# Degree histogram of a GNN kernel from threshold columns, written by short one-operand compares

**Profiler page.** The page is one execution under the profiler, slowest core; times in us unless marked ns, Lnnn a source line. Parts: engine busy times, 40 slices in busy tenths (PEclk is TensorE's granted clock), DMA queues, the critical chain, the costliest instruction groups (busy, mean ns, idle before and its releaser), DMA issues.

```text
span 2750.7 us, 23236 instructions
## 1 busy us (share of the span) xinstructions
PE 1433.2 (52%) x6355; PEld 1025.0 (37%) x6355; DVE 1171.3 (43%) x3143; ACT 349.7 (13%) x531; POOL 1975.8 (72%) x1963
## 2 busy tenths in 40 slices
PE   4433333432233333233348699999995877877100
PEld 3323333432222333233235365656552544544000
DVE  7676666665555555542225421221121122122288
ACT  2100000000000000000004232332321222222010
POOL 1577777778888888877754777777777777777540
PEclk8756666665555556556659899999997888988555
DMA  7121111111111111111112422221221222212575
GB/s 203 56 85 46 48 46 47 48 45 45 34 33 41 35 32 33 32 46 51 50 38 72 129 45 46 48 48 42 59 63 16 48 48 42 48 21 48 171 258 192
DMA packets 144747, 174.50 MB, mean 63 GB/s; under 512 B 61166, under 2 KB 113656, under 8 KB 144563
## 3 DMA queue, kind: packets, MB, share of 16 engines
q0 software_dynamic: 55424, 65.19, 11.9%
q1 hardware_dynamic: 76327, 76.53, 8.9%
q10 hardware_dynamic: 12940, 32.09, 3.4%
HBM read 114.90 MB, written 59.31 MB: 63 GB/s over the span
## 4 chain that ended last, share of the span: by engine, by line
issue 34%; POOL 33%; PE 16%; DVE 12%; DMA 2%; DVEq 1%; SPq 1%; ACT 1%; POOLq 0%; ACTq 0%
POOL big_h L518 27%; PE ps L780 10%; POOL ring L462 4%; DVE big_x L1541 2%; PE ps L796 2%; DVE big_t L1129 1%; DVE ring L1056 1%; DVE big_t L1130 1%; PE ps L842 1%; DMA ring<-hp_tab,g_idx 1%; PE ps L843 1%; PE ps L859 1%; PE ps L747 1%; PE ps L788 1%; SPq L321 1%
## 5 line engine op out<-in xcount | busy, mean ns | idle before, releaser
L462 POOL DMA_INDIRECT ring<-hp_tab,g_idx x832 | 1039.2, 1249 | 246.5 <-issue 229.7
L518 POOL DMA_INDIRECT big_h<-src_tab,f_idx x800 | 765.8, 957 | 239.7 <-issue 236.2
L780 PE MATMUL ps<-ring 128*128 128x128 f32 x1664 | 382.2, 423 | 899.0 <-issue 701.7
L780 PEld LDWEIGHTS ps<-ring 128*128 128x128 f32 x1664 | 358.2, 327 | 917.8 <-issue 874.8
L897 PE MATMUL ps<-big_t,big_x 128*128 (+1 forms) x896 | 382.4, 584 | 146.2 <-ACT big_x L646 126.6
L909 PE MATMUL ps<-big_x 128*112 128x256 f32 x1792 | 440.6, 389 | 10.0 <-ACT big_x L646 10.0
L1373 DVE TENSOR_TENSOR big_h<-big_h 128x128 f32<-128x128 f32 x25 | 7.3, 292 | 796.4 <-DMA big_h<-src_tab,f_idx 796.4
L909 PEld LDWEIGHTS ps<-big_x 128*112 128x112 f32 x1792 | 304.3, 177 | 104.4 <-issue 21.4
L897 PEld LDWEIGHTS ps<-big_t,big_x 128*128 128x128 f32 x896 | 178.9, 205 | 317.6 <-issue 220.9
L1064 DVE TENSOR_TENSOR big_h<-big_h,ps 128x128 f32 x104 | 30.1, 289 | 492.3 <-PE ps L780 456.6
L1056 DVE TENSOR_SCALAR ring<-iota_row,g_cols 128x128 f32<-128x128 f32 x832 | 227.4, 367 | 5.5 <-PE ps L747 3.4
(11 more groups left out here) (288 smaller groups left out, 1146.5 us busy)
## 6 DMA issues: line engine op xcount, KB each, us to landing
y_tab<-ring ACTq DMA_DIRECT2D x14, 1792.0 KB, 7.6
big_t<-y_tab SPq DMA_DIRECT2D x9, 2048.0 KB, 10.5
ring<-hp_tab,g_idx POOLq DMA_INDIRECT x832
big_h<-src_tab,f_idx POOLq DMA_INDIRECT x800, 2.4
rec_tab<-big_h SPq DMA_DIRECT2D x25, 384.0 KB
big_x<-x SPq DMA_DIRECT2D x7, 896.0 KB, 12.1
x_tab<-big_x SPq DMA_DIRECT2D x7, 896.0 KB
big_x<-x_tab SPq DMA_DIRECT2D x1, 6272.0 KB, 22.2
```

The source lines that it names most:

```text
L462: pool.indirect_dma_start(out=g_ring[:, s, j, :], out_offset=None, in_=hp_tab, in_offset=bass.IndirectOffsetOnAxis(ap=g_idx[:, h, s * ET + ...
L518: pool.indirect_dma_start(out=rec_in[:, s, j, :], out_offset=None, in_=src_tab, in_offset=bass.IndirectOffsetOnAxis(ap=f_idx[:, s, j:j + 1 ...
L780: mm = nc.tensor.matmul(ps[:, s, 0:P], g_ring[:, s, j, :], oh_ring[:, s, j, :], start=(j == 0), stop=(j == ET - 1))
```

**Timings so far.**

| what | value |
|---|---|
| time, median of 3 runs | 2762.04 us (2753.42 to 2762.67) |
| span of the profiled execution | 2750.7 us |
| GpSimd busy | 1975.8 us (72%) |
| TensorE matmul busy | 1433.2 us (52%) |
| VectorE busy | 1171.3 us (43%) |
| gathers L462 | 832, mean 1249 ns, 1039.2 us |
| compares L1156 and L1159 | 64 each, 2286 and 1220 ns, 224.4 us |

**Reference program.**

```python
# layer 1: 106,250 edges, sorted by dst
h   = relu(layernorm(x) @ Wp.T + bp)
agg = sqrt(segment_sum(edge_weight[:, None] * (h ** 2)[src], dst))
x   = x + h @ W1.T + b1 + agg @ W2.T + b2
# layer 2: 131,072 edges, NOT sorted, nodes 0..8191
# attention over incoming edges needs, for every node,
# where its run starts and ends once the edges are sorted by destination
e     = leaky_relu(a_src[fsrc] + a_dst[fdst])
alpha = segment_softmax(e, fdst)
...
```

**Modification.** The histogram's operands become threshold columns ("is at least v") for 128 low and 50 high values, in eight chunks of 128 edge columns; each column is one `tensor_scalar` on 128 bf16 elements, 45 to a planned piece (128 + 50 columns in four pieces). TensorE takes the columns with a stride, 64 matmuls to a piece. Differences of neighbouring thresholds are taken afterwards, by one more matmul and one subtraction. The columns lie in the space of `x`, which is therefore loaded again after the last histogram matmul. The marks move ahead of the histogram, the bias behind the positions.

```diff
-HIST_CH = 16
+HT = 128
+NHT = FC // HT
+NHI = NT + 1
+HPIECE = 2
+TPIECE = 4
...
+            sp.wait_ge(hist_mm, NHT * HPIECE)
+            for g in range(NG):
+                sp.dma_start(x_all[:, g * GT:(g + 1) * GT, :],
+                             x[g * GN:(g + 1) * GN, :].rearrange("(t p) d -> p t d", p=P)).then_inc(x_again, 16)
...
             def histogram(c):
-                pe.wait_ge(hist_rdy, c + 1)
-                for t in range(HIST_CH):
-                    mm = nc.tensor.matmul(ps[:, 4, 0:64], oh_lo[:, c % 2, t, :], oh_hi[:, c % 2, t, :],
...
+                if c % HPIECE == 0:
+                    pe.wait_ge(hist_rdy, c // HPIECE + 1)
+                else:
+                    pe.wait_ge(hist_mm, c)
+                n = HT // HPIECE
+                for t in range((c % HPIECE) * n, (c % HPIECE + 1) * n):
+                    mm = nc.tensor.matmul(ps[:, 4, 0:NHI], ge_lo[:, :, t], ge_hi[:, :, t],
...
-            def histogram(c):
-                if c >= 2:
-                    dve.wait_ge(hist_mm, c - 1)
-                cols = slice(c * HIST_CH, (c + 1) * HIST_CH)
-                V.tensor_tensor(oh_lo[:, c % 2], bc(iota_bf[:, :].unsqueeze(1), [P, HIST_CH, P]),
-                                bc(lo_bf[:, cols].unsqueeze(2), [P, HIST_CH, P]), ALU.is_equal).then_inc(dv, 1)
-                chain[0] += 1
-                V.tensor_tensor(oh_hi[:, c % 2], bc(iota_bf[:, 0:64].unsqueeze(1), [P, HIST_CH, 64]),
-                                bc(hi_bf[:, cols].unsqueeze(2), [P, HIST_CH, 64]), ALU.is_equal).then_inc(hist_rdy, 1)
+            def thresholds(c, piece):
+                if piece == 0:
+                    if c:
+                        dve.wait_ge(hist_mm, HPIECE * c)
+                    else:
+                        dve.wait_ge(ln_xn, NG)
+                cols = slice(c * HT, (c + 1) * HT)
+                n = (P + NHI + TPIECE - 1) // TPIECE
+                for v in range(piece * n, min((piece + 1) * n, P + NHI)):
+                    if v < P:
+                        op = V.tensor_scalar(ge_lo[:, v, :], lo_bf[:, cols], v - 0.5, None, ALU.is_ge)
+                    else:
+                        op = V.tensor_scalar(ge_hi[:, v - P, :], hi_bf[:, cols], v - P - 0.5, None, ALU.is_ge)
+                if piece == TPIECE - 1:
+                    op.then_inc(hist_rdy, 1)
...
             def add_bias(g):
                 if g == 0:
                     dve.wait_ge(bias_in, 32)
+                    dve.wait_ge(x_again, 16 * NG)
...
-    work += [("hist", c, 0) for c in range(FC // HIST_CH)]
-    work += [("bias", g, 0) for g in range(NG)]
-    work += [("cum", 0, 0), ("marks", 0, 0)]
+    work += [("marks", 0, 0)]
+    for c in range(NHT):
+        work += [("thr", c, i) for i in range(TPIECE)] + [("hist", HPIECE * c + i, 0) for i in range(HPIECE)]
+    work += [("cum", 0, 0)] + [("bias", g, 0) for g in range(NG)]
...
-        took = {..., "bias": 2.5, "turn": 4.0, "stage": 1.4, "hist": 3.4, "cum": 5.0, "marks": 8.0}[kind]
+        took = {..., "bias": 2.5, "turn": 4.0, "stage": 1.4, "thr": 6.5, "hist": 3.4, "cum": 5.0, "marks": 8.0}[kind]
```

More of the change, by code:

```diff
@@ L132, in gnn_ffn @@
         hi_bf = carve(big_t, 11 * FC + FC // 2, FC // 2).bitcast(BF16)
-        oh_lo = carve(big_t, 4 * FC, HIST_CH * P).bitcast(BF16).rearrange("p (s t c) -> p s t c", s=2, c=P)
-        oh_hi = carve(big_t, 8 * FC, HIST_CH * 64).bitcast(BF16).rearrange("p (s t c) -> p s t c", s=2, c=64)
+        ge_lo = carve(big_x, 0, P * HT // 2).bitcast(BF16).rearrange("p (c t) -> p c t", t=HT)
+        ge_hi = carve(big_x, P * HT // 2, NHI * HT // 2).bitcast(BF16).rearrange("p (c t) -> p c t", t=HT)
         b12 = carve(big_t, 6 * FC, 2 * D).rearrange("p (s d) -> p s d", s=2)
@@ L189, in gnn_ffn @@
         lower = sb("lower", [P, P])
+        apart_lo = sb("apart_lo", [P, P])
+        joint = sb("joint", [P, 64])
         ones = sb("ones", [P, P])
@@ L282, in gnn_ffn @@
         feat_tp = sem("feat_tp")
+        half_rdy, x_again = sem("half_rdy"), sem("x_again")
         bias_in, ln_rs, h_cp, feat_ev = sem("bias_in"), sem("ln_rs"), sem("h_cp"), sem("feat_ev")
@@ L440, in _ @@
                                base=0, pattern=[[1, P]], channel_multiplier=-1).then_inc(pool_c, 1)
+            pool.memset(apart_lo[:, :], 0.0).then_inc(pool_c, 1)
+            pool.wait_ge(pool_c, 7)
+            pool.affine_select(out=apart_lo[:, :], in_=apart_lo[:, :], compare_op=ALU.not_equal, fill=1.0,
+                               base=0, pattern=[[-1, P]], channel_multiplier=1).then_inc(pool_c, 1)
+            pool.wait_ge(pool_c, 8)
+            pool.affine_select(out=apart_lo[:, :], in_=apart_lo[:, :], compare_op=ALU.not_equal, fill=-1.0,
+                               base=-1, pattern=[[-1, P]], channel_multiplier=1).then_inc(pool_c, 1)
             pool.memset(aggT, 0.0).then_inc(clear, 1)
@@ L792, in histogram @@
             def histogram(c):
-                pe.wait_ge(hist_rdy, c + 1)
-                for t in range(HIST_CH):
-                    mm = nc.tensor.matmul(ps[:, 4, 0:64], oh_lo[:, c % 2, t, :], oh_hi[:, c % 2, t, :],
-                                          start=(c == 0 and t == 0), stop=(c == FC // HIST_CH - 1 and t == HIST_CH - 1))
+                if c % HPIECE == 0:
[5 more added lines that the diff above has]
+                    mm = nc.tensor.matmul(ps[:, 4, 0:NHI], ge_lo[:, :, t], ge_hi[:, :, t],
+                                          start=(c == 0 and t == 0), stop=(c == NHT * HPIECE - 1 and t == HT - 1))
                 mm.then_inc(hist_mm, 1)
@@ L809, in _ @@
                         pe.wait_ge(cum_rdy, 1)
-                        nc.tensor.matmul(ps[:, 4, 64:128], lower[:, :], cum[:, 0, :], start=True, stop=True)
-                        nc.tensor.matmul(ps[:, 4, 128:192], ones[:, :], cum[:, 0, :], start=True, stop=True).then_inc(cum_mm, 1)
+                        nc.tensor.matmul(ps[:, 4, 64:64 + NT], apart_lo[:, :], cum[:, 5, 0:NT], start=True,
+                                         stop=True).then_inc(cum_mm, 1)
+                        pe.wait_ge(cum_rdy, 2)
+                        nc.tensor.matmul(ps[:, 4, 128:192], lower[:, :], cum[:, 0, :], start=True, stop=True)
+                        nc.tensor.matmul(ps[:, 4, 192:256], ones[:, :], cum[:, 0, :], start=True, stop=True).then_inc(cum_mm, 1)
                     elif kind == "length":
@@ L1149, in halves @@
                 step(V.tensor_scalar(half_i, e_dst, 7, None, ALU.logical_shift_right))
-                step(V.tensor_copy(hi_bf, half_i))
-            def histogram(c):
-                if c >= 2:
-                    dve.wait_ge(hist_mm, c - 1)
-                cols = slice(c * HIST_CH, (c + 1) * HIST_CH)
-                V.tensor_tensor(oh_lo[:, c % 2], bc(iota_bf[:, :].unsqueeze(1), [P, HIST_CH, P]),
-                                bc(lo_bf[:, cols].unsqueeze(2), [P, HIST_CH, P]), ALU.is_equal).then_inc(dv, 1)
-                chain[0] += 1
-                V.tensor_tensor(oh_hi[:, c % 2], bc(iota_bf[:, 0:64].unsqueeze(1), [P, HIST_CH, 64]),
-                                bc(hi_bf[:, cols].unsqueeze(2), [P, HIST_CH, 64]), ALU.is_equal).then_inc(hist_rdy, 1)
+                V.tensor_copy(hi_bf, half_i).then_inc(half_rdy, 1)
+                dve.wait_ge(half_rdy, 1)
+            def thresholds(c, piece):
[13 more added lines that the diff above has]
+                    op.then_inc(hist_rdy, 1)
             def into_rows(at):
@@ L1179, in positions @@
             def positions():
-                dve.wait_ge(hist_mm, FC // HIST_CH)
-                V.tensor_copy(cum[:, 0, :], ps[:, 4, 0:64]).then_inc(cum_rdy, 1)
-                dve.wait_ge(cum_rdy, 1)
+                dve.wait_ge(hist_mm, NHT * HPIECE)
+                step(V.tensor_copy(joint[:, 0:NHI], ps[:, 4, 0:NHI]))
+                step(V.tensor_tensor(cum[:, 5, 0:NT], joint[:, 0:NT], joint[:, 1:NHI], ALU.subtract))
+                V.memset(scrap[:, 3:4], 0.0).then_inc(cum_rdy, 1)
                 dve.wait_ge(cum_mm, 1)
-                step(V.tensor_copy(cum[:, 2, :], ps[:, 4, 128:192]))
+                V.tensor_copy(cum[:, 0, 0:NT], ps[:, 4, 64:64 + NT]).then_inc(cum_rdy, 1)
+                dve.wait_ge(cum_mm, 2)
+                step(V.tensor_copy(cum[:, 2, :], ps[:, 4, 192:256]))
                 step(V.tensor_tensor_scan(cum[:, 1, :], ones[:, 0:64], cum[:, 2, :], 0.0, ALU.mult, ALU.add))
                 step(V.tensor_tensor(cum[:, 1, :], cum[:, 1, :], cum[:, 2, :], ALU.subtract))
-                step(V.tensor_tensor(cum[:, 1, :], cum[:, 1, :], ps[:, 4, 64:128], ALU.add),
+                step(V.tensor_tensor(cum[:, 1, :], cum[:, 1, :], ps[:, 4, 128:192], ALU.add),
                      V.tensor_scalar(has[:, :], cum[:, 0, 0:NT], 0.0, None, ALU.is_gt))
@@ L1239, in do @@
                     swap_stage(a, b)
-                elif kind == "hist":
-                    histogram(a)
+                elif kind == "thr":
+                    thresholds(a, b)
```

(9 more changed lines are left out.)

**Estimate beforehand.** GpSimd's gathers were taken to set the pace; about 195 us gained was nearly all given back to the key-row wait, the last multiply coming near 1436 against 1427.74 us, so some 8 us later: 2770 us, range 2744 to 2806.

**Effect.** Slower: a run takes 5.5% more time than it did.

The changed kernel took 2912.94 us (median of 4 runs, 2907.66 to 2917.84), the kernel before 2761.71 us beside it: a ratio of 1.0554, 95% interval 1.0534 to 1.0573. It is slower by 151 us; 2770 us were forecast, and the range ended at 2806.

A forecast was written before the change was run, and what follows sets the result against it.

The forecast's parts named there:

- The gain: Histogram groups of the gather stage: one-operand compares end the stretching of gathers, 32 x 6.1, about 195 us gained.
- The estimate of 0.10 to 0.17 us a compare: VectorE's constant compare of 128 bf16 elements, estimated from the one-hots; 45 take 5 to 8 us.
- The wait: Marks behind the sort: VectorE stands from about 624 to 853 us for key rows; gathers run out of buffers near 670.
- the other 52 at 10.4 us: Groups after group 51 run at 10.4 us each, bringing the last multiply to about 1418 us, against 1427.74 before.
- 18 us of other losses: Added to the last multiply: 8 us for the bias's two-operand additions, 10 us for small stretches and reloading x.
- the 877 us forecast for it: Multiply of group 51, the second group after group 49's near 862 us, expected near 877 us.
- the 1436 us of the forecast's sum: Time of the gather stage's last multiply: about 1418 us, plus some 8 us and 10 us.
- The strongest way to a slower time: Compares of 0.20 us make a threshold step 11.4 us; VectorE sets the pace in 32 steps, 32 us more, 2800 us.

**Why the prediction was wrong.**

**Main cause of the measured outcome.** The change moved the marks, which read the sorted keys back, ahead of the histogram; there VectorE waits 220 us for keys that are still being copied row by row, and the gathers, which set the pace, stood still for 199 us. With the marks alone put back the kernel took 2665.66 us, 3.4% faster than before; with the marks alone moved in the kernel before it took 2956.85 us, 198 us slower. This costs more than the whole slowdown of 151 us. The stride of the histogram matmuls is a second cost: with 7 of 8 of them reading adjacent elements the kernel took 141 us less (2771.99 us), though with the marks put back the same edit was worth only 83. Together they outweigh a gain that is real: with both away the kernel took 2582.57 us.

**The gain was right.** The forecast was that one-operand compares leave the gathers nearly alone, so that 32 groups lose 6.1 us each, about 195 us. With both costs taken away the kernel is 178 us faster than before, and its 832 gathers took 853.6 us, 186 us less than before. The estimate of 0.10 to 0.17 us a compare was near: 45 took 4.7 to 5.4 us in the changed kernel, 0.10 to 0.12 each.

**The wait was right.** The forecast had the gathers stop near 670 us and the first multiply behind the wait near 862. They stopped at 671.3, and the multiply came at 865.9. So the price of the main cause was in the sum, and the forecast did not fail there.

**The step that failed** is "the other 52 at 10.4 us": the 52 groups of edges behind the wait were to run at the gathers' full pace. From the multiply of group 51 at 886.5 us to the last one at 1582.1, 52 groups took 13.4 us each, 695.6 us instead of 541. The forecast had counted 18 us of other losses; the remaining 137 us are nearly all of the 143 us by which the forecast was low (group 51 itself came 9.5 us later than the 877 us forecast for it). The forecast priced only what VectorE does in a step. TensorE's side of the diff, operands taken with a stride of 128 elements, had no term in it, though the diff shows the index `ge_lo[:, :, t]`. A strided matmul took 0.17 us, so 128 of them took 21.7 us at the end of each chunk (128 edge columns, worked over five groups); at the 0.053 us of the old histogram they would have taken 6.8 us. With 56 of 64 reading adjacent elements the matmuls of a chunk took 6 to 7 us, a chunk 54 us in place of 71, the 52 groups 10.9 us each, and the kernel 2771.99 us. That this is within 2 us of the forecast is partly luck: the last multiply of that run came at 1446.6 us, 10 us behind the 1436 us of the forecast's sum.

**How 21.7 us off the pacing engine became 19 us a chunk.** The matmuls sit in TensorE's order ahead of a group's multiply, so GpSimd's buffer comes free late (5 to 8 us of waiting), and VectorE may not overwrite the columns until they are read (15 to 16 us of waiting). VectorE then runs its next pieces of 45 compares close behind each other beside the gathers that are also late, and two gathers in most chunks take 5 to 6 us instead of 0.94. With nearly all compares left out this second half went (72 us less), the first stayed. With the matmuls cut to an eighth GpSimd no longer waited, and four of seven chunks ran at 52 to 54 us with all compares in place. That the held gathers are the wake of the matmuls is only in part shown: with an eighth of the matmuls 8 gathers were still held over 3.5 us, and with all of them but the marks put back 4, against 16 in the changed kernel. What decides in one case whether a gather is caught is open. The strongest way to a slower time that the forecast named, compares of 0.20 us, did not occur.

**What bears on the stride beforehand.** The Trainium skill, page "Advanced Engine Details and Errata", section "SBUF Cachelines", says that accesses in a row which each fall on another 16-byte line pay a penalty. The traces agree for TensorE's operands: elements 256 bytes apart made a matmul take 0.17 us in the changed kernel, and with adjacent ones 56 matmuls took 1.61 us, 0.029 us each.

**What to carry to other kernels.**

When work is moved forward in the order of an engine, look up in the trace when the thing that it waits for is there: here a transfer of 220 us ran under work that the wait was moved in front of, and an engine that works in order passed the hole on to all others. When a layout is turned so that the writer writes adjacent elements, someone reads with a stride: price that reader from a measured row, or measure it by itself, even if it is an engine at half load. And look at what such work stands ahead of in its engine's order: here it delayed the multiply that frees a buffer of the pacing engine. Whether the same matmuls spread over more steps would have cost less was not tried.

**What the runs showed of the hardware.**

- Reading both operands at a stride of 256 bytes set the pace of a bf16 matmul of 128x128 by 50 columns at 0.17 us, at a granted clock of 1.00 and of 0.50 alike. In the run with both kinds a weight load took 0.28 us with the stride and 0.10 us with adjacent elements, on average. Which of the two operands sets the pace was not tried.
- While the strided matmuls of the changed kernel ran, VectorE's eight one-hots of a group took 5.0 to 5.8 us and gathers beside them up to 4.0 us; elsewhere they take 2.1 and 0.94 us. Once the one-hots had ended, the gathers beside the same matmuls mostly took 0.94 to 1.1 us. Beside matmuls that read mostly adjacent elements the one-hots took 2.5 to 3.2 us. The Trainium skill, page "SBUF — State Buffer", section "Who interferes with whom", names the port pair that VectorE and GpSimd share as the only place of contention; here both slowed down together while TensorE read with a stride, and no run isolates TensorE's part in it.
- The same 45 compares on VectorE let gathers through at 0.94 to 1.1 us (VectorE then needs 4.9 to 5.5 us) or hold one back until they are all done (4.7 us, and a gather of 4.6 to 5.8 us). The same section of the Trainium skill says that, in VectorE's two-port modes, whichever starts first blocks the other for the whole instruction; a gather held back over a row of 45 instructions is longer than that, and no run here shows which mode the compares ran in.
